# Two transformer layers on one core: the second layer's first loads moved into the first layer's last batch, x loaded first, a new order of layer 0, and the row of maxima sent from ScalarE

### Which function is being tuned?

```python
def reference(...):
    x = L0_attn_x                                   # (16, 512, 128)
    xn = _layernorm(x, axis=-1)
    x = x + _L0_attn_ref(xn, ...) + _L0_ffn_ref(xn, ...)
    xn = _layernorm(x, axis=-1)
    x = x + _L1_attn_ref(xn, ...) + _L1_ffn_ref(xn, ...)
    return x

# layer 0, attention
scores = (q @ k^T + q_rope @ k_rope^T) / sqrt(HD + D_R), causal
attn = softmax(scores) @ v;  return attn @ W_o
# layer 0, soft mixture of experts
sn = rmsnorm(slot_embeds, slot_norm_gamma)
logits = einsum('bnd,esd->bnes', rmsnorm(x), sn)
dispatch, combine = softmax over n, softmax over (e, s)
slots = einsum('bnd,bnes->besd', xn, dispatch)
eo = gelu(slots @ w1 + b1) @ w2 + b2
out = einsum('bmd,bnm->bnd', eo, combine)
# layer 1, experts
ye = silu(x @ w_gate) * (x @ w_up) @ w_down;  y = sum of the 8 chosen, weighted, + the shared expert
```

### What was edited?

- x of batch 0 becomes the first load of the program. Layer 0's loads are divided between SyncE's and ScalarE's queues; b2 comes later, at a step `load_heads`.
- The normalising and turning of the slot vectors (`snT`) becomes a step of the program, eight steps ahead of the first logits. The two memsets of v_aug move from VectorE to GpSimd.
- Raw weights of layer 1 (q, kv up and down, gate, masks, bias, expert gate weights) have memory of their own through both layers. Their 14 loads are issued by ScalarE, one ahead of each of the last 14 exponentials of layer 0's last batch; x1 of batch 0 is loaded by SyncE there too. In layer 1 the splits of weights into high and low parts stand in other places, with waits of their own.
- The DMA of the row of maxima is issued by ScalarE instead of SyncE, in both layers.
- ORDER0 is another list of the same steps.
- The wait for the last x1 store at layer 0's end is gone; layer 1's loads of x1 wait for their stores.

```diff
 ORDER0 = (
-    ("exp", 0, 0, 4), ("logits_s", 0, 0), ("exp", 0, 0, 5), ("exp", 0, 0, 6), ("soft_s", 0, 0),
-    ("max", 0, 1, 8), ("exp", 0, 0, 7), ("attnT", -1, 0), ("load_heads", 0, 2), ("values", 0, 0, 0),
...
+    ("exp", 0, 0, 1), ("attnT", -1, 0), ("exp", 0, 0, 2), ("max", 0, 1, 5), ("exp", 0, 0, 3), ("max", 0, 1, 6),
+    ("load_heads", 0, 2), ("exp", 0, 0, 4), ("max", 0, 1, 7), ("max", 0, 1, 8), ("max", 0, 1, 9),
...
 def layer0_program(batches):
     steps = [(name, i + ahead) + tuple(rest) for i in range(-2, batches + 2) for name, ahead, *rest in ORDER0]
-    return [x for x in steps if 0 <= x[1] < batches]
+    steps = [x for x in steps if 0 <= x[1] < batches]
+    first = min(steps.index(x) for x in (("logits_s", 0, 0), ("logits_c", 0, 0)))
+    return steps[:first - 8] + [("snT", 0, 0)] + steps[first - 8:]
...
-        loads = [(ident[:], a["ident"]), (mask[:], a["mask"]), (cos[:], a["cos"]), (sin[:], a["sin"]),
-                 (slot_nat[:], a["L0_ffn_slot_embeds"].rearrange("e s d -> (e s) d").rearrange("(m p) d -> p m d", p=P)),
...
+        loads = [(ident[:], a["ident"]), (w_kvd[:], a["L0_attn_W_kv_down"]), (w_q[:], a["L0_attn_W_q"]),
+                 (w_k[:], a["L0_attn_W_k_up"]), (cos[:], a["cos"]), (sin[:], a["sin"]), (w_v[:], a["L0_attn_W_v_up"]),
+                 (mask[:], a["mask"])]
+        act_loads = rope + [
+            (gamma[:], a["L0_ffn_norm_gamma"].partition_broadcast(P)),
+            (slot_nat[:], a["L0_ffn_slot_embeds"].rearrange("e s d -> (e s) d").rearrange("(m p) d -> p m d", p=P)),
+            (slot_gamma[:], a["L0_ffn_slot_norm_gamma"].partition_broadcast(P)), (w_o[:], a["L0_attn_W_o"])]
...
         @block.sync
         def _(sp):
+            sp.dma_start(x_in[:], a["L0_attn_x"][0].rearrange("(t p) d -> p t d", p=P)).then_inc(x_loaded.sem, 16)
             for dst, src in loads:
                 sp.dma_start(dst, src).then_inc(loaded, 16)
...
-                if name == "turn_max":
-                    emptied(sp, f"turn_max{b}_{n}")
-                    sp.dma_start(q_st[K_MAX0:K_ALL0, n % 2], max_row[:, n % 2]).then_inc(row_in.sem, 16)
+                if name == "load_heads" and (b, n) == (0, 2):
+                    for dst, src in b2_loads:
+                        sp.dma_start(dst, src).then_inc(late_loaded, 16)
+                if name == "load_heads" and (b, n) == (batches - 1, G - 1):
+                    sp.wait_ge(stored.sem, stored.at(0, 16))
+                    sp.dma_start(early.x_in[:], x1_dram[0].rearrange("(t p) d -> p t d", p=P)
+                                 ).then_inc(early.x_loaded.sem, 16)
...
         @block.scalar
         def _(act):
+            for dst, src in act_loads:
+                act.dma_start(dst, src).then_inc(act_loaded, 16)
             act.dma_start(w1_in, a["L0_ffn_w1"].rearrange("e d h -> d e h")).then_inc(w1_loaded, 16)
             for dst, src in late_loads:
                 act.dma_start(dst, src).then_inc(late_loaded, 16)
-            act.wait_ge(prep_pe, 1)
-            nc.scalar.activation(snT[:, 0], ps_any[:, 0], ACT.Copy).then_inc(prep_act, 1)
-            act.wait_ge(prep, 13)
-            act.wait_ge(loaded, all_loaded)
...
+                    emptied(act, f"turn_max{b}_{n}")
+                    act.dma_start(q_st[K_MAX0:K_ALL0, n % 2], max_row[:, n % 2]).then_inc(row_in.sem, 16)
                 if name == "exp":
                     u, g = which[1], G * b + n
                     if u == 0 and g >= 2:
                         act.wait_ge(pv_done.sem, pv_done.at(g - 1, 0))
                     act.wait_ge(exp_full.sem, exp_full.at(g, u + 1))
+                    k = len(early.loads) - (G - n) * len(EXP0) + u if b == batches - 1 else -1
+                    if k >= 0:
+                        act.dma_start(*early.loads[k]).then_inc(early.loaded, 16)
...
-            act.wait_ge(stored.sem, stored.at(batches, 0))
...
         @block.tensor
         def _(pe):
             pe.wait_ge(loaded, all_loaded)
-            pe.wait_ge(prep, 14)
-            for c in range(4):
-                ins = pe.transpose(ps_any[:, 0, c * P:c * P + P], slot_n[:, c], ident[:])
-            ins.then_inc(prep_pe, 1)
-            pe.wait_ge(prep_act, 1)
-            pe.wait_ge(prep, 15)
...
+                if name == "snT":
+                    pe.wait_ge(slots_ok, 9)
+                    turned("snT0", [slot_n[:, c] for c in range(4)])
...
# layer 1
-        loads = [(masks[HD1 * r:HD1 * r + HD1, half], a["maskT"][HD1 * half:HD1 * half + HD1])
-                 for r in range(2) for half in range(2)]
-        loads += [(ident[:], a["ident"]), (masks[:, 2], a["maskT"]),
-                  (w_kvd_in, a["L1_attn_w_kv_down"]), (gate_in, a["L1_ffn_gate_w"]),
-                  (bias[:], a["L1_ffn_expert_bias"].partition_broadcast(P)), (w_q_in, a["L1_attn_w_q"]),
-                  (w_kvu_in, a["L1_attn_w_kv_up"])]
...
         split_in = [(w_kvd, w_kvd_in), (gate_w, gate_in), (w_q, w_q_in),
-                    (w_kvu[:].rearrange("p c s n -> p c (s n)"), w_kvu_in)]
-        split_late = [(w_g, w_g_in), (w_u, w_u_in), (w_d, w_d_in)]
+                    (w_kvu[:].rearrange("p c s n -> p c (s n)"), w_kvu_in), (w_g, w_g_in)]
+        split_late = [(w_u, w_u_in), (w_d, w_d_in)]
...
         @block.scalar
         def _(act):
...
-            act.wait_ge(loaded, all_loaded)
-            for w, src in split_in:
-                nc.scalar.activation(w[:, 0], src, ACT.Copy, scale=W_SCALE).then_inc(weights_hi, 1)
+            act.wait_ge(early.loaded, early.all)
+            def high_weights(parts):
+                for w, src in parts:
+                    nc.scalar.activation(w[:, 0], src, ACT.Copy, scale=W_SCALE).then_inc(weights_hi, 1)
+            high_weights(split_in[:4])
...
         @block.tensor
         def _(pe):
-            pe.wait_ge(loaded, all_loaded)
-            pe.wait_ge(prep, 12)
-            pe.wait_ge(weights_lo, len(split_in))
+            pe.wait_ge(early.loaded, early.all)
...
+                if name in ("lat", "gate", "qk") and b == 0:
+                    pe.wait_ge(weights_lo, len(split_in) - 1)
...
+class Early:
+    def __init__(self, ctx, nc, a):
+        self.stage = ctx.enter_context(nc.sbuf_tensor("stage", [P, STAGE], F32))
...
+        self.loads = [(masks[HD1 * r:HD1 * r + HD1, half], a["maskT"][HD1 * half:HD1 * half + HD1])
+                      for r in range(2) for half in range(2)]
+        self.loads += [(masks[:, 2], a["maskT"]), (w_kvd, a["L1_attn_w_kv_down"]), (gate, a["L1_ffn_gate_w"]),
+                       (self.bias[:], a["L1_ffn_expert_bias"].partition_broadcast(P)), (w_q, a["L1_attn_w_q"])]
+        of = a["L1_attn_w_kv_up"]
+        self.loads += [(w_kvu[:, k:k + H * HD1], of[:, k:k + H * HD1]) for k in (0, H * HD1)]
+        of = a["L1_ffn_w_gate"]
+        self.loads += [(w_g[:, k:k + E1 // 2], of[:, k:k + E1 // 2]) for k in (0, E1 // 2)]
+        self.loads += [(w_g[:, E1], a["L1_ffn_shared_gate_w"])]
+        self.all = 16 * len(self.loads)
```

More of the change, by code:

```diff
@@ L145 @@
[L145 to L149, removed]
@@ L201, in by_act0, with layer0 @@
     return name in ("xnT", "ckv", "v", "attnT", "out", "soft_s", "soft_c", "hidden", "turn_max")
-def layer0(nc, a, x1_dram, batches):
+def layer0(nc, a, x1_dram, batches, early):
     with ExitStack() as ctx:
@@ L218, in layer0 @@
         ps_any = ctx.enter_context(nc.psum_tensor("ps_any", [P, RING, T], F32))
-        ident = sb("ident", [P, P])
+        ident = early.ident
         ident_h = sb("ident_h", [P, P], BF16)
@@ L314, in layer0 @@
         row_in = sig("row_in", 16)
-        stored = sig("l0_stored", 16)
+        stored = early.stored
         stats_ok = sig("stats_ok", 2 * TB + 1)
@@ L333, in layer0 @@
         rec_ok = sig("rec_ok", 1)
[L335 removed]
+        w1_loaded, w1_hi, w1_ok, snT_hi = [plain(n) for n in ("w1_loaded", "w1_hi", "w1_ok", "snT_hi")]
         xf_hi = sig("xf_hi", 2)
@@ L383, in _ @@
                 n = which[0]
-                if name == "load":
+                if name == "load" and b:
                     if b:
@@ L596, in low_part @@
                                                       op0=ALU.mult, op1=ALU.subtract)
-            for name, b, *which in program:
+            for at, (name, b, *which) in enumerate(program):
                 n = which[0]
+                if at == after_scale:
+                    dve.wait_ge(loaded, all_loaded)
+                    dve.wait_ge(act_loaded, all_act)
+                    nc.vector.tensor_copy(ident_h[:], ident[:]).then_inc(prep, 1)
+                    nc.vector.tensor_copy(mask_h[:], mask[:]).then_inc(prep, 1)
+                if name == "snT":
+                    slots_normed()
+                    bank = full(dve, "snT0")
+                    dve.wait_ge(snT_hi, 1)
+                    low_part(bank, snT, 1.0).then_inc(drained["dve"], 1)
                 if name == "norm":
@@ L754, in snT_part @@
                 return snT[:, c]
-            for name, b, *which in program:
```

(91 more changed lines are left out.)

179 lines of the change are left out of this document (97 added, 82 removed).

### What did one profiled run look like?

How to read it: one execution, slowest core, us unless ns; L and a number is a source line. 1 busy time by engine, 2 the same in 40 slices (tenths; PEclk the granted TensorE clock), 3 DMA queues, 4 the chain that set the end, 5 groups by cost and what they waited for, 6 DMA issues and landing times.

```text
span 3094.8 us, 63911 instructions
## 1 busy us (share of the span) xinstructions
PE 2884.3 (93%) x23492; PEld 1512.2 (49%) x23492; DVE 2310.2 (75%) x4199; ACT 1802.6 (58%) x3771; POOL 1314.4 (42%) x1223
## 2 busy tenths in 40 slices
PE   3999999999999984999999999999999999999997
PEld 1555555555555551444444444444444444444443
DVE  4777777777777755778878878878778778778874
ACT  2777766667776763555555555555555555555543
POOL 0433333333333321544544554554554554544543
PEclk8999999999999996999999999999999999999998
DMA  4222222222222214444444444444444444444442
GB/s 112 59 57 54 53 72 68 54 59 56 59 52 61 68 29 131 117 119 115 120 122 116 120 122 115 121 121 115 123 119 116 122 120 115 126 117 115 118 120 69
DMA packets 271910, 297.70 MB, mean 96 GB/s; under 512 B 30832, under 2 KB 235760, under 8 KB 271088
## 3 DMA queue, kind: packets, MB, share of 16 engines
q1 hardware_dynamic: 249936, 276.88, 35.2%
q10 hardware_dynamic: 21664, 16.73, 1.7%
HBM read 141.46 MB, written 25.69 MB: 54 GB/s over the span
## 4 chain that ended last, share of the span: by engine, by line
PE 51%; DMA 3%; DVE 3%; issue 2%; SPq 2%; ACT 1%; POOL 0%; DVEq 0%; ACTq 0%; POOLq 0%
PE l_ps_out L1643 8%; PE l_ps_any L1543 6%; PE l_ps_any L1545 6%; PE l_ps_any L1544 6%; PE l_ps_any L1668 5%; PE l_ps_exp L1626 4%; PE l_ps_any L1675 4%; PE l_ps_exp L1628 4%; PE l_ps_any L1601 3%; DMA l_y_rec<-rec_scratch 2%; PE l_ps_sum L1654 2%; PE l_ps_exp L1630 2%; SPq L1173 1%; DVE l_neg_max L1466 1%; PE l_ps_any L1606 1%
## 5 line engine op out<-in xcount | busy, mean ns | idle before, releaser
L1260 POOL TENSOR_TENSOR l_hid<-l_hid,l_spread 128x512 f32<-128x512 f32 x256 | 327.9, 1281 | 655.1 <-DVE l_hid L1495 480.3
L1347 ACT ACTIVATE l_probs<-l_ps_exp 128x512 f32<-128x512 f32 x640 | 376.8, 595 | 211.4 <-PE l_ps_exp L1630 201.0
L673 DVE TENSOR_REDUCE neg_max<-ps_any 128x1 f32<-128x384 f32 (+3 forms) x704 | 411.0, 634 | 115.7 <-PE ps_any L800 113.7
L536 ACT ACTIVATE probs<-ps_exp 128x512 f32<-128x512 f32 x640 | 352.1, 607 | 41.5 <-PE ps_exp L815 28.4
L455 POOL TENSOR_SCALAR_AFFINE_SELECT probs<-probs 128x512 f32<-128x512 f32 x256 | 160.0, 637 | 458.9 <-ACT probs L536 457.4
L1466 DVE TENSOR_REDUCE l_neg_max<-l_ps_any 128x2 f32<-128x768 f32 (+2 forms) x384 | 316.1, 862 | 35.4 <-PE l_ps_any L1606 34.4
L1626 PE MATMUL l_ps_exp<-l_q_a,l_k_a 128*128 128x512 f16 (+3 forms) x1024 | 306.4, 300 | 10.3 <-DMA l_q_b<-l_max_row 6.5
L1643 PE MATMUL l_ps_out<-l_probs,l_v 128*64 128x512 f32 (+3 forms) x2048 | 303.9, 439 | 0.7 <-ACT l_yT L1322 0.7
L1499 DVE TENSOR_TENSOR l_hw<-l_hid,l_hw 128x512 f16<-128x512 f32 x272 | 257.9, 953 | 60.2 <-ACT l_hw L1330 60.0
L1353 ACT ACTIVATE l_hid<-l_ps_any 128x512 f32<-128x512 f32 x272 | 162.4, 597 | 236.3 <-PE l_ps_any L1545 217.9
L1628 PE MATMUL l_ps_exp<-l_q_b,l_k_b 65*128 65x512 f16 (+3 forms) x1024 | 295.2, 300 | 0.0
(11 more groups left out here) (262 smaller groups left out, 6731.5 us busy)
## 6 DMA issues: line engine op xcount, KB each, us to landing
l_spread<-route_scratch SPq DMA_DIRECT2D x128, 512.0 KB, 4.7
l_q_a<-l_q_hi SPq DMA_DIRECT2D x256, 128.0 KB, 2.4
l_y_rec<-rec_scratch SPq DMA_DIRECT2D x128, 256.0 KB, 4.3
l_q_b<-l_q_lo SPq DMA_DIRECT2D x128, 128.0 KB, 2.4
l_k_a<-l_k_hi SPq DMA_DIRECT2D x128, 128.0 KB, 3.2
l_k_a<-l_k_lo SPq DMA_DIRECT2D x128, 128.0 KB, 2.8
l_k_b<-l_k_hi SPq DMA_DIRECT2D x128, 128.0 KB, 2.9
q_st<-rot_hi SPq DMA_DIRECT2D x64, 128.0 KB
```

The source lines that it names most:

```text
L536: nc.scalar.activation(probs[:, n % 2, u], ps_exp[:, (10 * g + u) % 3], ACT.Exp, scale=float(HD0 + DR) ** -0.5).then_inc(exp_done.sem, 1)
L673: nc.vector.tensor_reduce(neg_max[:, n % 2, heads[0]:heads[0] + k, t], src, AX.X, ALU.max, negate=True).then_inc(drained["dve"], 1)
L1260: nc.gpsimd.tensor_tensor(at, at, spread[:, c % 3, n % SPREAD], ALU.mult).then_inc(weighted.sem, 1)
L1347: nc.scalar.activation(probs[:, n % 2, u], ps_exp[:, (5 * p + u) % ST_BANKS], ACT.Exp, scale=float(HD1) ** -0.5).then_inc(exp_done.sem, 1)
```

### What were the times without the change?

| what | value |
|---|---|
| time, median of 3 executions | 3094.39 us (3092.55 to 3098.5) |
| profiled execution: its own time, span | 3096.49 us, 3094.8 us |
| busy share of the span | TensorE 93%, VectorE 75%, ScalarE 58%, GpSimd 42% |
| one batch of layer 0, 216 to 282 us: busy | TensorE 61.94, VectorE 50.19, ScalarE 47.18 of 66 us |
| DMA traffic, 0 to 10, 10 to 20, 20 to 30, 30 to 40 us | 235, 297, 60, 0 GB/s |
| SyncE's last ten load issues for layer 1, on the chain of waits | 1160.82 to 1166.35 us |
| 1156 to 1188 us, between the layers: TensorE busy, clock | 0.66 us, 0.55 |
| clock in 10 us steps, 1180 to 1220 us | 0.50, 0.50, 0.67, 0.63 |
| 1188 to 1250 us, first steps of layer 1: TensorE busy, clock | 44.01 us, 0.76 |
| 1250 to 3095 us, layer 1: TensorE busy, clock | 1796.92 of 1845 us, 0.99 |
| layer 1: TensorE waiting for the row of maxima | 6.5 us in all |

### What happened to the run time?

The kernel needs nearly the same time, 0.2% less.

The changed kernel takes 3089.40 us (median of 10 executions, 3087.48 to 3095.74), the kernel before 3096.45 us on the same occasions (10, 3092.55 to 3099.26). The ratio is 0.998, with a 95% interval of 0.997 to 0.9989: faster, but by 7 us and not by 46. The profiled execution of the changed kernel has a span of 3089.8 us.

What follows compares the result with a forecast made beforehand. TensorE was taken to bound both layers' steady parts; gains of 17 us at the start, 27 between the layers and 2 from the row of maxima sum to 46 us, giving 3048 us, range 3026 to 3070.

Steps and rivals of the forecast that it cites:

- at the start: Start of the kernel: x loaded first, slot work later, fewer loads on SyncE's queue; gain 17 us after a 5 us charge.
- between the layers: Between layer 0 and layer 1: early weight loads shorten TensorE's waits; gain 27 us.
- the row of maxima: Layer 1: TensorE waited 6.5 us for this row; issuing it from ScalarE's queue may give 2 us.
- layer 0's steady part: Layer 0's batches: new order has under 4 us per batch to win, ScalarE issues may cost; zero, plus or minus 12 us.
- strongest way to a slower kernel: New order and ScalarE's issues delay exponentials; each of 16 batches loses 3.5 us, 56 us in all, giving 3104 us.
- first turning of x: Start: with x loaded first, xnT is turned at about 10 us, a gain of 22 us.
- the big weights w1 and w2: Start: their 4 MB now load beside the small stack transfers; charged 5 us.
- the later slot work: Start: slot vector work comes later, part of the 22 us gain before the weights' charge; no cost of its own.
- TensorE's wait for the normalised x: Between the layers: 31.8 us wait, cut by 21 us through early loads and statistics beside the weights' high parts.
- The 14 added issues: End of layer 0: fourteen issues of about 0.6 us on ScalarE between the last exponentials cost perhaps 3 us.
- The split of the expert weights: Between the layers: the later 9.7 us wait for this should fall by 6 us, as w_g is loaded early.
- The clock was to give 3 us: Between the layers: the granted clock, 0.50 to 0.67, should recover a little earlier, giving 3 us.

### Why was the prediction wrong?

It forecast 3048 us in a range of 3026 to 3070; the kernel took 3089.4. The change was forecast to win 46 us: 17 at the start, 27 between the layers, 2 from the row of maxima, and nothing in layer 0's steady part. In the two traces the start won 12.9 us and the seam between the layers 22.3, while layer 0's batches lost 10.5 and layer 1's 19.9, which leaves 4.8 us (7 us by the medians).

**The step that failed: the row of maxima on ScalarE's queue was taken as a gain of 2 us.** The forecast looked at the 6.5 us for which TensorE waited for the row in layer 1, and not at what ScalarE owes others in the time it now spends issuing. These issues, moved from SyncE to ScalarE, are the main cause of the missing gain. With layer 1's row put back on SyncE alone the changed kernel fell from 3089.4 to 3065.7 us, inside the predicted range; with both layers' rows put back it took 3061.5 us, so that this one part cost 28 us. Put alone into layer 1 of the kernel before, it made that 19.5 us slower (3096.4 to 3115.9). TensorE's wait for the row did shrink, from 6.5 to 3.5 us over 14 batches; beside it a new wait of 9.2 us for VectorE's low part of the keys appeared, and the one for VectorE's maxima grew from 5.0 to 10.2 us.

**How it costs.** ScalarE is idle for over 40% of the time in layer 1, so its average share says that 0.5 us is free. But right behind the row's copy it had another copy ready, l_hw, the high part of an expert's hidden values. At the place of one batch that was followed through both traces, l_hw began 0.16 us after the start of the row's copy before the change; with a wait for the row's copy and the 0.53 us issue between them it began 0.91 us after. VectorE waited for l_hw, its later low part of the keys (k_lo) came 0.75 us late as well, and TensorE, which in layer 1's steady part was busy for 1657.2 of 1697.9 us before the change, had nothing else in its order. An extra issue on ScalarE that nobody needed, put beside the row's own from SyncE, cost 11.0 us (3065.7 to 3076.7), though it held ScalarE for 0.31 us only. So the issue costs time even where the row arrives by the old queue; whether its shorter length explains why it is 11 and not 24 us stays open. Four rows for each of 16 batches make 64 issues; the loss of layer 1, 19.9 us in the traces, is 0.31 us for each. The Trainium skill, "DMA: Bandwidth & Descriptors", section "Issuing engines are not separate DMA queues", says that starting transfers from several engines only saves the sequencer time of starting them; the traces agree in that in layer 1 the row lands after 1.7 to 1.8 us from SyncE and 1.7 us from ScalarE, and TensorE's wait for it changed by 3 us only. What changed is that the issue time moved from an engine with nothing to compute to one that had.

A second effect goes with it. VectorE's operation on l_hw (a subtraction that gives its low part), which takes 0.68 us undisturbed, is stretched where it runs beside a GpSimd sum: to 1.69 us at one place before, and to 1.96 us at the same place of the changed kernel. There it ends 0.56 us after the sum in both kernels, and the sum itself is 0.71 us later, measured from the row's copy. Its mean rose from 953 to 998 ns over 238 of them, 10.7 us of VectorE in all. The lines in the kernel before and then in the changed one (busy, mean ns, idle before):

```profile
L1499 DVE TENSOR_TENSOR l_hw<-l_hid,l_hw 128x512 f16<-128x512 f32 x238 | 225.7, 953 | 49.4 <-ACT l_hw L1330 49.4
```

```profile
L1546 DVE TENSOR_TENSOR l_hw<-l_hid,l_hw 128x512 f16<-128x512 f32 x238 | 236.4, 998 | 70.7 <-ACT l_hw L1366 65.7
```

The idle time ahead of them rose as well, by 21.3 us, and the mean was 957 ns again with layer 1's row on SyncE. The Trainium skill, "GPSIMD Engine Reference", section "Specifications", lists GpSimd's SBUF interfaces as shared with VectorE, with contention for VectorE instructions that run in a 2-port mode or have two SBUF inputs. The trace agrees: this operation has two such inputs, and it took 0.68 us alone and 1.69 to 1.96 us beside the sum. How much of the 19.9 us is this stretching and how much plain lateness was not separated.

**Layer 0's steady part was counted as zero.** The forecast took the new order and the added issues together as zero, plus or minus 12 us. For the order that was right: the changed kernel took 3090.7 us with the old order of layer 0 and 3089.4 with the new one, with 68.9 and 68.7 us per batch. For the issues it was not: with the row back on SyncE in layer 0 alone a batch fell from 68.7 to 67.9 us and the kernel took 3078.2 us. The forecast had named ScalarE's issues there as a risk within plus or minus 12 us; it had not named any for layer 1. Its strongest way to a slower kernel, exponentials that come late and 3.5 us lost per batch, had the issues right but neither the path nor the size. The issues cost 0.7 to 0.8 us per batch, and TensorE's wait for ScalarE's Gelu fell from 18.1 to 7.8 us over 13 batches when they went back to SyncE. (A batch of layer 0 took 68.3 us before the change; the stretch of 66 us that the forecast called one batch is a little less.)

**The start: forecast 17 us, measured 12.9, and what was lost is not what was charged.** TensorE's first turning of x moved from 33.55 to 12.49 us, 21.1 us against the 22 forecast. The first scores began at 34.36 instead of 52.62 us, 18.3 us earlier. The forecast charged 5 us to the big weights w1 and w2 that now load beside the small stack transfers. They did fill the queues (380 GB/s around 15 us), but from the first turning to the first scores the kernel before took 19.07 us, and the changed kernel with the old order of layer 0, whose weights load at the same time, took 19.21 (11.70 to 30.91 us). So the big weights cost nearly nothing, and the other 2.7 us of the changed kernel's 21.87 are the new order's: it puts the rotary products ahead of k, VectorE does its five rotary operations first and k_lo only at 24.21 us, and SyncE's stores of k wait for that. SyncE's issues in the changed kernel, q's last and k's first:

```profile
19.01 0.60 SPq L403 DMA_DIRECT2D stack_scratch<-q_hi  x1
24.93 1.16 SPq L403 DMA_DIRECT2D stack_scratch<-k_hi  x2
```

With the old order they follow each other:

```profile
19.93 0.61 SPq L403 DMA_DIRECT2D stack_scratch<-q_hi  x1
20.59 1.26 SPq L403 DMA_DIRECT2D stack_scratch<-k_hi  x2
```

Of the 18.3 us won at the first scores 5.4 were lost again by the first x1 store. The engines from the first scores to that store, in the kernel before and then in the changed one (stretch; busy us of PE, PEld, DVE, ACT, POOL; clock, DMA share, GB/s):

```profile
52.60:152.60 100.00, 89.69 (x782) 51.42 (x782) 75.28 (x154) 63.86 (x144) 33.18 (x35) 0.93 0.20 51
```

```profile
34.30:139.70 105.40, 89.23 (x764) 52.02 (x768) 76.40 (x165) 62.98 (x142) 32.01 (x34) 0.89 0.19 50
```

TensorE is busy for the same time in both, so what was added is waiting. The largest new wait is the one of 4.3 us for the normalised slot vectors. Their preparation ran on VectorE from 23.13 to 26.57 us in the kernel before, when TensorE had not begun; the change put it behind the first scores, and VectorE gets to it at 54.00 us only, after a split of w of 4.43 us and the maxima of scores. The forecast counted the later slot work as pure gain. With the old order of layer 0 this wait was 6.6 us. This is read from the traces; no run moved the slot work alone.

The clock is 0.6 us of it at most, though its mean over the first 100 us fell from 0.90 to 0.85: with layer 1's row alone back on SyncE it was 0.93 over the same 100 us, with the same waits, and the first x1 store came at 138.97 instead of 139.61 us.

**Between the layers: forecast 27 us, measured 22.3** (24.7 from the last x1 store to the first output store, less 2.4 for a longer last batch). The parts differ from the forecast. TensorE's wait for the normalised x was cut from 31.8 to 8.9 us, 22.9 against 21. The 14 added issues were to cost 3 us. The last batch grew by 2.4 us (49.5 to 51.9), and by 1.5 us (to 51.0) with layer 0's row back on SyncE. So 0.9 us of the 2.4 are the row's issues, and 1.5 are left for the added ones and the new order together. The split of the expert weights was to give 6 us and gave almost none. Instead of one wait of 9.7 us for it there is one of 4.4 us for w_u, and the wait for VectorE's l_hid grew from 1.7 to 5.4 us: VectorE splits the same weights in the same crowded stretch, with w_u's low part still 2.44 us on the chain. The clock was to give 3 us. It was 0.76 over the first 62 us of layer 1's work before (1188 to 1250 us, TensorE busy 44.01) and 0.84 in the changed kernel (1166 to 1228 us, 44.71). But from 1158 us to the first output store TensorE's busy time only fell from 183.73 to 182.37 us, so a quicker clock gave hardly more than 1.4 us.

With the row left on SyncE in both layers, the rest of the change gave 35.0 us (3096.43 to 3061.47), against the 44 us that the forecast had for it. So of the 39 us between the forecast gain of 46 and the measured one of 7, the row of maxima is 30 (28 us lost where 2 were to be won) and the start and the seam together are 9.

### What carries over to other kernels?

An issue of a DMA is work of the engine that issues it. Before it moves to an engine that computes, look in the timeline at what that engine starts next and who waits for it; its average idle share says nothing about that place. Where a change shortens an idle stretch at the start or at a seam, cut both traces at one event per batch, as an offset won once can be eaten by a fraction of a microsecond in every batch. Work that is moved behind the start is free only if the engine that does it is free there: here VectorE came to it late, and TensorE waited 4.3 us. And in a kernel in which one engine is busy for 98% of the time, each new delay of a producer by 0.7 us can come out at the end, even where the changed wait itself got shorter.

### What was not expected of the hardware?

An issue on ScalarE's queue has no fixed length: the row into one SBUF partition range of q took 0.53 us (0.57 us from SyncE), the same 4 KB into a DRAM row 0.31 us. ScalarE's own copies overlap by about 0.1 us (0.25 us long, the next 0.16 us after), and a wait for its own result takes that overlap away, 0.09 us here, on top of the issue.
